# More turns of the identity on TensorE in the opening of a language-model tower on eight cores

### Which function is being tuned?

```python
x = tok_emb[tokens] + pos_emb[jnp.arange(T)][None]      # 64 x 128 tokens, D = 256
for l in range(4):
    xp = x @ W_in[l].T                                  # 256 -> 2 * 512
    x_in, x_gate = jnp.split(xp, 2, axis=-1)
    u = silu(causal_conv4(x_in, conv_w[l]) + conv_b[l])
    Bu = u @ W_B[l].T                                   # 512 -> 64
    hs = scan(lambda h, bu: 0.95 * h + 0.05 * bu, Bu)   # over the 128 tokens
    y = (hs @ W_C[l].T + D_vec[l] * u) * silu(x_gate)
    z = y @ W_out[l].T + x
    x = (z - mean(z)) * rsqrt(var(z) + 1e-5) * ln_g[l] + ln_b[l]
h = x
h = h + attention(layernorm(h))
h = h + fp8_ffn(layernorm(h))
```

### What does the change do?

The 28 turns of the identity ahead of the first turned embeddings become 60. Between the first turned embeddings and the first x product stand 8 more turns, and 24 more stand between the residual's turn and the first gate product. They write the same unread bank as the others. Nothing else is changed.

```diff
+                def turn_identity(count):
+
+                    for n in range(count):
+                        nc.tensor.transpose(turn[:, n % 2, 0:P], ident[:], ident[:])
+
                 pe.wait_ge(consts_made, 4)
-                for n in range(28):
-                    nc.tensor.transpose(turn[:, n % 2, 0:P], ident[:], ident[:])
-                embedded(0), x_half(0, 0), embedded(1), x_half(0, 1), x_half(1, 0), embedded(2), x_half(1, 1)
-                residual(0), gate_half(0, 0), gate_half(0, 1), states_in(0), embedded(3), gate_half(1, 0)
+                turn_identity(60)
+                embedded(0), turn_identity(8), x_half(0, 0), embedded(1), x_half(0, 1), x_half(1, 0), embedded(2)
+                x_half(1, 1), residual(0), turn_identity(24), gate_half(0, 0), gate_half(0, 1), states_in(0), embedded(3), gate_half(1, 0)
```

### Where does the old version spend its time?

How to read it: one execution, slowest core, us unless ns; L and a number is a source line. 1 busy time by engine, 2 the same in 40 slices (tenths; PEclk the granted TensorE clock), 3 DMA queues, 4 the chain that set the end, 5 groups by cost and what they waited for, 6 DMA issues and landing times.

```text
span 332.3 us, 9821 instructions; the slowest of 8 cores (328.9 to 332.3 us)
## 1 busy us (share of the span) xinstructions
PE 304.8 (92%) x3756; PEld 282.8 (85%) x3756; DVE 294.5 (89%) x691; ACT 231.4 (70%) x462; POOL 221.9 (67%) x202
## 2 busy tenths in 40 slices
PE   5769999999999999999999889999999998897953
PEld 5669999999999999999999789678787885696842
DVE  2378998998999999999999988799878999999794
ACT  2379997798889878988887955885756485461711
POOL 7656899988886879886888988777530642551230
PEclk9769999999999999999999999999999999999995
DMA  5854601301220011010000000000000000000001
GB/s 115 195 144 82 172 16 49 112 25 40 65 82 29 6 63 65 2 34 34 32 2 1 2 0 2 3 4 2 2 4 2 2 22 2 16 22 2 4 33 48
DMA packets 8382, 12.75 MB, mean 38 GB/s; under 512 B 1552, under 2 KB 4752, under 8 KB 8336
## 3 DMA queue, kind: packets, MB, share of 16 engines
q1 hardware_dynamic: 7952, 11.08, 12.1%
q0 software_dynamic: 384, 1.05, 1.3%
HBM read 11.07 MB, written 1.05 MB: 36 GB/s over the span
## 4 chain that ended last, share of the span: by engine, by line
PE 68%; DVE 13%; issue 12%; ACT 3%; another core or an unknown queue 1%; POOL 1%; POOLq 0%; DVEq 0%; ACTq 0%
PE bank L1238 29%; PE bank L1299 13%; PE bank L1254 4%; PE bank L1272 2%; PE bank L1270 2%; PE bank L1287 2%; PE bank L1440 2%; PE bank L1322 2%; PE bank L1458 2%; PE bank L1474 2%; PE bank L1585 1%; PE bank L1489 1%; DVE nmx L1064 1%; DVE u_all L963 1%; DVE lmax L1039 1%
## 5 line engine op out<-in xcount | busy, mean ns | idle before, releaser
L963 DVE SCALAR_TENSOR_TENSOR u_all<-bank,par,u_all 128x254 f32<-128x254 f32 (+2 forms) x192 | 77.5, 466 | 8.3 <-ACT u_all L626 7.4
L1238 PE MATMUL bank<-xh,win_h 128*128 128x256 f32 x288 | 60.9, 294 | 5.0 <-DVE u_all L963 3.5
L1238 PE MATMUL bank<-xl,win_h 128*128 128x256 f32 x288 | 58.0, 284 | 0.0
L1238 PE MATMUL bank<-xh,win_l 128*128 128x256 f32 x288 | 57.9, 283 | 0.0
L1238 PEld LDWEIGHTS bank<-xh,win_h 128*128 128x128 f32 x288 | 45.1, 195 | 6.6 <-issue 6.3
L429 POOL TENSOR_TENSOR ul_all<-u_all,uh_all 128x512 fp32r<-128x512 f32 x32 | 41.3, 1294 | 8.0 <-ACT u_all L645 7.8
L1238 PEld LDWEIGHTS bank<-xh,win_l 128*128 128x128 f32 x288 | 45.2, 194 | 0.0
L1238 PEld LDWEIGHTS bank<-xl,win_h 128*128 128x128 f32 x288 | 44.9, 193 | 0.1
L435 POOL TENSOR_TENSOR yl<-u_all,yh 128x512 fp32r<-128x512 f32 x32 | 41.1, 1293 | 2.0 <-ACT yh L568 1.8
L1299 PE MATMUL bank<-wo_h,yh 128*128 128x256 f32 x128 | 36.0, 281 | 0.0
L1299 PE MATMUL bank<-wo_l,yh 128*128 128x256 f32 x128 | 35.7, 279 | 0.0
(11 more groups left out here) (185 smaller groups left out, 852.3 us busy)
## 6 DMA issues: line engine op xcount, KB each, us to landing
win_raw<-in_win SPq DMA_DIRECT2D x7, 512.0 KB
wo_raw<-in_wo SPq DMA_DIRECT2D x4, 512.0 KB, 4.8
wc_raw<-in_wc SPq DMA_DIRECT2D x8, 128.0 KB
out<-zn SPq DMA_DIRECT2D x8, 128.0 KB, 1.7
win_raw<-in_win SPq DMA_DIRECT2D x2, 256.0 KB
wb_raw<-in_wb SPq DMA_DIRECT2D x4, 128.0 KB
win_raw<-in_wqk SPq DMA_DIRECT2D x1, 512.0 KB
win_raw<-in_wv SPq DMA_DIRECT2D x1, 256.0 KB
```

What stands on the lines that cost most here:

```text
L963: nc.vector.scalar_tensor_tensor(dst[:, :, n:T], src[:, :, 0:T - n], par[:, k_par, 4 * m + 3 - n:4 * m + 4 - n], dst[:, :, n:T], ALU.mult, ...
L1238: last = nc.tensor.matmul(outp, l(k), r(k), start=(n == 0), stop=(n == 3 * chunks - 1))
```

### How fast was the old version?

| | |
|---|---|
| median of 3 executions | 333.32 us (332.28 to 333.43) |
| profiled execution | 334.14 us |
| its span, slowest core (core 1) | 332.3 us (all cores 328.9 to 332.3) |
| mean granted TensorE clock, by core | 0.975 to 0.981 of full |
| TensorE (PE) busy | 304.8 us, 92% |
| VectorE (DVE) busy | 294.5 us, 89% |
| ScalarE (ACT) busy | 231.4 us, 70% |
| GpSimd (POOL) busy | 221.9 us, 67% |

### What did the forecast say?

TensorE was taken to bound the kernel where the change acts. The 24 turns' 4.1 us less 2 us from the clock, or 4.1 us if it falls, became 2 to 4 us: 333.3 + 2.7 = 336.0 us, range 333.2 to 338.0.

### Did it help?

Change in run time: +1.3%.

The changed kernel takes 337.02 us (median of 6 executions, 336.73 to 337.69) against 333.38 us before (6 executions). The ratio is 1.0129, with a 95% interval of 1.0096 to 1.0162: slower by about 1.3%.

A forecast was written before the change was run, and what follows sets the result against it.

The forecast's parts named there:

- what moves the first gate product moves the end: From 19.70 us on TensorE does not idle, so what moves the first gate product should move the end.
- The allowance that VectorE would take up part of a delay later: Of the 2 to 4 us delay, a part is perhaps taken up later, where VectorE sets the pace; 2.7 us kept.
- the clock stays up, and this gives less than the turns take: From 19.70 to 25.55 us, a full clock saves some 2 us against 4.1 us for 24 turns: about 2 us later.
- where the prediction had it stay: The next x product, released at 19.70 us by VectorE's taps, was to stay where it was.
- the price of a turn: Turns of the identity: 4.74 / 28 = 0.17 us each at the full clock; 60 take 10.2 us, 24 about 4.1 us.
- released by a queue, so the delay at the front is hidden: ScalarE starts the taps only at 16.08 us, released by a queue, so the x product's first half ending near 15.1 costs nothing.

### Why was the prediction right in direction and size, and where its steps failed?

The forecast was 336.0 us, within 333.2 to 338.0 us, and slower as the likeliest outcome. Measured were 337.02 us against 333.38 us, 3.6 us more where 2.7 us were forecast. The sum behind it had one of the two causes only, and it came near partly by luck: on core 1, for which it was worked out, the change won 1.0 us.

**The main cause.** There are two losses, both ahead of the first gate product, and a delay of that product is passed on to the end. The first: 24 turns stand in a list that TensorE works through without a gap. They put 2.98 us instead of 0.35 us between the residual's turn and the gate product. With these 24 turns as the only change the kernel took 335.24 us against 332.93 us, 2.3 us more. The second: with the longer turning at first, four of the eight cores (one die) are held up. ScalarE there reads the first embeddings that TensorE turned up to 4 us after TensorE's record of the turn has ended, and the first product on them starts late. With 60 turns at first as the only change, die 0 (cores 0 to 3) ended at 327.7 us and die 1 (cores 4 to 7) at 332.4 us, against 330.5 and 329.5 us before, and the kernel took 335.2 to 336.7 us against 332.93 us. On the slowest core of the changed kernel ScalarE read the first turned embeddings at 14.73 us instead of 11.07 us. These 3.7 us and the 2.6 us of the turns are its 6.3 us to the first gate product, of 6.1 us to the end.

**Right: what moves the first gate product moves the end.** From that product's start to the end of the span it is 306.4 us before and 306.2 to 306.3 us after, on the slowest core of either kernel and on the other one compared, and over all cores 306.3 to 307.0 us and 305.9 to 306.3 us. The allowance that VectorE would take up part of a delay later was not borne out.

**Right: the clock stays up, and this gives less than the turns take, on a core without the hold-up.** The prediction had the stretch from the next x product to the residual's turn shortened by some 2 us if the clock was full. On core 1 the x products ran at the full clock, and this stretch went from 25.55 - 19.70 = 5.85 us to 22.08 - 18.32 = 3.76 us, 2.1 us less. But the stretch also began 1.4 us earlier, as the taps did (14.72 instead of 16.08 us), where the prediction had it stay. So the residual's turn came 3.5 us earlier, and the 24 turns took back only 2.6 us of it. On core 5, which was held up, the clock fell to half again at 21.5 to 24.5 us, and nothing was won.

**Wrong: the price of a turn.** The prediction divided the row of 28 turns and got 0.17 us for one at the full clock. The row mixes two speeds. On core 5 of the changed kernel, the windows of the identity's turns show (stretch, its length, busy time and number of turns, granted clock, DMA share, GB/s; a window also counts the turns that its edges cut):

```profile
1.70:4.00 2.30, 2.30 (x11) 1.00 0.45 128
...
8.00:10.00 2.00, 2.00 (x21) 1.00 0.40 114
```

In the first window a turn takes about 2.30 / 11 = 0.21 us, in the last about 2.00 / 21 = 0.10 us, and each of the 24 later turns 2.6 / 24 = 0.11 us. The spacing is two to one, so TensorE starts at its lower level, 1.2 GHz, though the granted clock of the profile reads 1.00 there. The Trainium skill, page "TensorE: Matmul & The Clock Gate", Part 1, lists 1.2 GHz as the default of the idle engine and 2.4 GHz for the busy one; the spacing agrees. So the 24 turns cost 2.6 us and not 4.1 us, and the first 60 ended at 11.2 us on core 1 and not at 11.9 us. Turns that were put too dear stood in for the hold-up, which was missing in the sum: with 2.6 us for them and the 2 us that the clock gives back, the sum is 333.3 + 0.6 = 333.9 us. That is the luck in the number.

**Wrong: "released by a queue, so the delay at the front is hidden".** On core 1 before, the wait ahead of the taps at 16.08 us was taken for one on a queue and not on TensorE. The taps wait for the first half of the x product and for the load of the parameters. That load is issued at 2.5 us. It landed 6.5 us later on core 1 after the change, and in neither kernel later on any core where the landing is recorded (on core 1 before it is not). So it should have been there near 9 us. The rows before the change (TensorE, then ScalarE) show the hold-up's picture instead:

```profile
13.12 0.63 PE L1238 MATMUL bank<-xl,win_h 128*128 128x256 f32 x2
```

```profile
16.08 1.02 ACT L626 ACTIVATE u_all<-bank,par 128x256 f32<-128x256 f32 x2 [3.47 <-remote]
```

TensorE's record of the product ended at 13.75 us, and its reader went on only at 16.08 us, on a die that also lacks semaphore events in its trace. That it was the same thing is read from these rows and was not tried by itself. Core 1 was the slowest core of that execution. After the change die 1 had the hold-up, and core 1 was free of it.

**Wrong: one core for all.** All rows of the forecast came from core 1, the slowest before. The time after the change is set by cores 4 to 7, whose first gate product stood at 22.3 to 23.2 us before. Core 5 before was already at 22.48 us where core 1 stood at 25.91 us. It had less to win back, it lost 3.7 us at the front, and the sum had no term for that.

**What brings the hold-up on** (the late reading of TensorE's first results on one die) is narrowed down, not settled. It stays when the 8 turns ahead of the x product are left out (335.2 to 336.7 us), when 16 wide products with half as many recorded matmuls take the place of the 60 turns (ScalarE reads at 14.47 us on core 3), and when zeros are turned (335.11 us, reads at 14.76 us). With 44 turns, which end at 9.4 us on core 3, ahead of embeddings turned as early as before, two cores are caught (14.54 us on core 3) and the kernel takes 334.72 us, a ratio of 1.0034. So it is worse with more TensorE work at the start, and it follows neither the data nor the lateness of the embeddings' turn. The kernel before is not free of it: with 28 turns it came a step later and cost less.

In all eight profiles the late readings stand on one die only, and it is the one whose cores lack semaphore events in the opening (2576 to 2650 of them, against 2744 to 2750 on the other die). Whether the events are lost because of the hold-up, or the recording of the trace itself holds TensorE up, is open: no run parts the two, and none shows why it takes one die. The three experiments made on one chip had it on die 1, those on two other chips on die 0. The record of a matmul doesn't tell when its result was there. The Trainium skill, page "Perfetto Trace Analysis", section "Per-instruction lifecycle", says that TensorE's end is an estimate from the instruction's size and not observed. This case is in line with it: a turn recorded as over at 11.84 us had its reader wait until 14.73 us, with no other operand to wait for.

### What carries over to other kernels?

Work that keeps TensorE's clock up is free only where TensorE would wait anyway: compare the idle time ahead of the instruction where it is put (here none ahead of the first gate product) with its price at the full clock (24 turns cost 2.6 us). On a kernel timed by its slowest core, read the opening of every core and not of the slowest alone; a change can shorten the path of some cores and still lose. Where a row mixes two levels of the clock, its mean is the price at neither. Judge a step of TensorE by when its reader goes on, not by the end that its own row gives. Where the profile names no releaser, don't take it for a queue; look first whether the trace lacks semaphore events there.

### What had not been expected of the hardware

- One die's TensorE results came late in the opening, with the first turned embeddings read only at 14.3 to 14.9 us on each core fully caught, in all six kernels with more than 28 turns of work at first: on die 1 in three profiles (60 turns with the 8 and 24, with the 8, and alone), on die 0 in the other three (wide products, 44 turns, zeros). Without it, 60 turns at first gave 327.3 to 327.9 us on the other die, shorter than any core of the profile before (328.9 to 332.3 us).
- The die with the late readings is, in all eight profiles, the one with about 100 to 170 semaphore events fewer per core in its trace. The kernel before has it too, on die 0, with readings up to 2.3 us late one step later.
- The column of the granted clock reads 1.00 from the start, while the identity's turns are 0.21 us apart until 5 to 8 us, depending on the core, and 2.6 / 24 = 0.11 us apart in the row of the 24 turns.
